# Projections of q, k and v from f16 halves with scaled weights, from chunk 4 on

**Profiler page.** One profiled execution on the slowest core, in us unless ns is written; L12 is line 12 of the kernel. 1 busy time (PEld: TensorE's weight loads), 2 busy tenths in 40 slices (PEclk: granted clock), 3 DMA queues, 4 the chain that ended last, 5 costly groups with the idle time before them and its releaser, 6 DMA issues.

```text
span 947.6 us, 17768 instructions
## 1 busy us (share of the span) xinstructions
PE 931.2 (98%) x6382; PEld 555.4 (59%) x6382; DVE 652.5 (69%) x1524; ACT 440.5 (46%) x876; POOL 100.8 (11%) x126
## 2 busy tenths in 40 slices
PE   9999889999999999999999999999999999999997
PEld 6877655665656556565564646555555555555644
DVE  7687889657776767777578585857575857576243
ACT  5677555545544544444434343443434343434232
POOL 0110021102020110202002020201011111101000
PEclk9999999999999999999999999999999999999999
DMA  6442313240512305132130504141414141111010
GB/s 210 123 100 84 63 45 79 54 92 1 123 22 66 78 0 125 19 79 43 36 88 18 106 20 101 23 98 26 96 29 93 32 90 44 22 44 23 1 23 23
DMA packets 29158, 57.90 MB, mean 61 GB/s; under 512 B 7616, under 2 KB 10432, under 8 KB 29120
## 3 DMA queue, kind: packets, MB, share of 16 engines
q1 hardware_dynamic: 26960, 49.54, 21.3%
q0 software_dynamic: 2160, 7.87, 5.3%
HBM read 24.35 MB, written 16.25 MB: 43 GB/s over the span
## 4 chain that ended last, share of the span: by engine, by line
PE 89%; DVE 6%; ACT 2%; SPq 1%; DMA 1%; issue 1%; ACTq 0%; DVEq 0%
PE ffp L406 38%; PE wp L406 17%; PE acc L406 15%; PE yp L406 13%; PE acc L461 2%; PE wp L510 2%; PE yp L490 1%; PE wp L424 1%; SPq L330 1%; DMA xa<-x 1%; DVE den L1190 1%; ACT xn L783 1%; DVE h_lo L1038 1%; ACT q_all L798 0%; DVE att L1174 0%
## 5 line engine op out<-in xcount | busy, mean ns | idle before, releaser
L406 PE MATMUL ffp<-h_hi,w 128*128 128x512 f16 x704 | 267.3, 380 | 0.0
L406 PE MATMUL ffp<-h_lo,w 128*128 128x512 f16 x704 | 266.8, 379 | 0.0
L1038 DVE SCALAR_TENSOR_TENSOR h_lo<-ffp,h_hi 128x512 f16<-128x512 f32 x152 | 104.0, 688 | 146.8 <-ACT h_hi L840 146.6
L840 ACT ACTIVATE h_hi<-ffp 128x512 f16<-128x512 f32 x152 | 90.1, 592 | 161.8 <-PE ffp L406 161.6
L406 PE MATMUL acc<-h_hi,w 128*128 128x512 f16 x320 | 121.4, 379 | 0.0
L406 PE MATMUL acc<-h_lo,w 128*128 128x512 f16 x320 | 121.3, 379 | 0.0
L406 PEld LDWEIGHTS ffp<-h_hi,w 128*128 128x128 f16 x704 | 68.8, 98 | 89.0 <-issue 11.3
L406 PEld LDWEIGHTS ffp<-h_lo,w 128*128 128x128 f16 x704 | 69.0, 98 | 77.2
L406 PE MATMUL yp<-w,h_hi 128*128 128x256 f16 x496 | 110.4, 273 | 0.0
L406 PE MATMUL yp<-w,h_lo 128*128 128x256 f16 x496 | 110.2, 273 | 0.0
L1543 POOL DMA_DIRECT2D out<-fo x15 | 13.4, 892 | 548.0 <-ACT fo L846 548.0
(11 more groups left out here) (249 smaller groups left out, 1672.5 us busy)
## 6 DMA issues: line engine op xcount, KB each, us to landing
q_dup<-q_all SPq DMA_DIRECT2D x256, 64.0 KB
x1n<-x SPq DMA_DIRECT2D x16, 512.0 KB, 3.4
out<-x1n SPq DMA_DIRECT2D x15, 512.0 KB, 2.8
out<-fo POOLq DMA_DIRECT2D x15, 512.0 KB, 5.4
xa<-x SPq DMA_DIRECT2D x14, 512.0 KB, 3.4
pos_rows<-pos_rows_in SPq DMA_DIRECT2D x16, 256.0 KB, 3.0
h_hi<-k SPq DMA_DIRECT2D x2, 512.0 KB, 8.5
xa<-x SPq DMA_DIRECT2D x2, 256.0 KB, 2.9
```

What stands on the lines that cost most here:

```text
L406: return nc.tensor.matmul(dst, lhs, rhs, start=start, stop=stop)
L840: nc.scalar.activation(dst, hidden_bank(n, second)[:], ACT.Relu).then_inc(s_hh, 1)
L1038: return nc.vector.scalar_tensor_tensor(out=dst, in0=src, scalar=scalar, in1=hi, op0=sign_op, op1=ALU.subtract)
```

**Starting point.**

| | before |
|---|---|
| median of 3 runs | 949.01 us (948.48 to 949.39) |
| the profiled execution's own time | 949.32 us |
| its span | 947.6 us |
| TensorE (PE) busy | 931.2 us, 98% |
| VectorE (DVE) busy | 652.5 us, 69% |
| ScalarE (ACT) busy | 440.5 us, 46% |
| GpSimd (POOL) busy | 100.8 us, 11% |
| mean granted TensorE clock | 0.996 |
| chain that ended last | PE 89%, DVE 6%, ACT 2% |
| issue of a GpSimd store, mean | 0.89 us |
| issue to landing, medians | 2.9 to 8.5 us |

**Computes.**

```python
def _layernorm(x, axis=-1, eps=1e-05):
    m = jnp.mean(x, axis=axis, keepdims=True)
    v = jnp.var(x, axis=axis, keepdims=True)
    return (x - m) / jnp.sqrt(v + eps)

# x: (2, 4096, 256) float32; Wq, Wk, Wv, Wo: (256, 256); 16 heads of 16
q = relu(einsum('ble,fe->blf', x, Wq) + bq)
k = relu(einsum('ble,fe->blf', x, Wk) + bk)
v = einsum('ble,fe->blf', x, Wv) + bv
# per head; sin and cos depend on the position alone
q_ = concatenate([q * sin, q * cos], axis=-1)
k_ = concatenate([k * sin, k * cos], axis=-1)
kv = einsum('nld,nlm->ndm', k_, v)
z = 1.0 / maximum(einsum('nld,nd->nl', q_, k_.sum(axis=1)), 1e-4)
attn = einsum('nld,ndm->nlm', q_, kv) * z[:, :, None]
# attention(x) = attn @ Wo.T + bo
# ffn(x): three products with weights of +1 and -1 (1024, 1024, 256 features),
#         relu and doubling after the first two
x = x + _layernorm(attention(_layernorm(x)))
x = x + _layernorm(ffn(_layernorm(x)))
```

**Patch.** From chunk 4 on, both halves of x and of the weights for q, k and v are f16, the weights multiplied by a power of two. The power is found on the chip: row maxima on VectorE, a round trip through DRAM that puts all of them on every partition, and a chain of small operations. The results are scaled down where q, k and v leave PSUM. Chunks 0 to 3 keep float32r. Some preparations of the feed-forward weights move to later chunks, and x of chunk 4 is loaded ahead of the copies of q of chunk 0.

```diff
 OUT_SCALE = 8.0 / H1_SCALE
-SHARE_BITS = int(np.float32(2.0 / P).view(np.uint32))
+SHARE = 64.0
+FIRST_HALF = 4
+EXPONENT = 0x7F800000
+TINY = 2.0 ** -100
+W_TOP = 2.0 ** 14
+ATT_DOWN = 2.0 ** -9
...
 def shape_tables():
...
         wkv_lo = sb("wkv_lo", [P, KE, 2 * E], F32R)
+        wkvs_hi = sb("wkvs_hi", [P, KE, 2 * E], F16)
+        wkvs_lo = sb("wkvs_lo", [P, KE, 2 * E], F16)
+        wqs_hi = sb("wqs_hi", [P, KE, E], F16)
+        wqs_lo = sb("wqs_lo", [P, KE, E], F16)
         wo_hi = sb("wo_hi", [P, KE, E], F32R)
         wo_lo = sb("wo_lo", [P, KE, E], F32R)
+        w_top = sb("w_top", [P, 4])
...
+        w_up = sb("w_up", [P, 4])
+        w_down = sb("w_down", [P, 4])
...
+        pos_down = sb("pos_down", [P, 2, T, 2])
         bq_col = sb("bq_col", [P, KE])
...
         xn = sb("xn", [P, T, E])
-        xt_hi = sb("xt_hi", [P, KE, CH], F32R)
-        xt_lo = sb("xt_lo", [P, KE, CH], F32R)
+        xt_hi = sb("xt_hi", [P, KE, CH], F16)
+        xt_lo = sb("xt_lo", [P, KE, CH], F16)
         q_all = sb("q_all", [P, KE, L])
...
         zero_w = sb("zero_w", [P, CH], F16)
-        share = sb("share", [P, P], F32R)
-        bkv_hl = sb("bkv_hl", [P, 2 * E], F32R)
+        share = sb("share", [P, P], F16)
+        bkv_hl = sb("bkv_hl", [P, 2 * E], F16)
         hm = sb("hm", [P, 2, KE, PW])
...
         qsc1 = sb("qsc1", [P, 2, KE, CH])
+        with ExitStack() as early:
+            first_x = tuple(tuple(early.enter_context(nc.sbuf_tensor("first_%d_%s" % (n, part), [P, KE, CH], F32R))
+                                  for part in ("hi", "lo")) for n in range(2))
         att = sb("att", [P, KE, CH])
         num_e = sb("num_e", [P, KE, CH])
+        ob = sb("ob", [P, T, E])
+        x2_hi = sb("x2_hi", [P, KE, CH], F16)
+        x2_lo = sb("x2_lo", [P, KE, CH], F16)
         den = sb("den", [P, CH])
...
         x1n = sb("x1n", [P, T, E])
-        ob = sb("ob", [P, T, E])
         low_half, high_half = mask[:, 4:5], mask[:, 5:6]
-        x2_hi = sb("x2_hi", [P, KE, CH], F16)
-        x2_lo = sb("x2_lo", [P, KE, CH], F16)
         h1_hi = sb("h1_hi", [P, KF, CH], F16)
...
         def halves(a):
...
-            return (att_hi, att_lo) if isinstance(a, int) and a == 1 else (xt_hi, xt_lo)
+            return first_x[a % 2] if full(a) else (xt_hi, xt_lo)
+
+        def full(a):
+
+            return isinstance(a, int) and a < FIRST_HALF
...
         def pick(ap, i):
...
             load_x(3)
+            load_x(4)
             load_rows(0, 0)
             load_xr(0)
-            for a in range(4, 6):
-                load_x(a)
+            load_x(5)
+            load_x(6)
             load_rows(1, 1)
-            for a in range(6, NB + 2):
+            for a in range(7, NB + 2):
                 load_x(a)
...
             def project_q(a, banks=wp):
...
                 hi, lo = halves(a)
+                w_hi, w_lo = (wq_hi, wq_lo) if full(a) else (wqs_hi, wqs_lo)
                 for h in range(KE):
                     m = slice(h * P, (h + 1) * P)
-                    passes(banks[h][:], [((wq_hi[:, k, m], wq_lo[:, k, m]), (hi[:, k, :], lo[:, k, :]))
+                    passes(banks[h][:], [((w_hi[:, k, m], w_lo[:, k, m]), (hi[:, k, :], lo[:, k, :]))
                                       for k in range(KE)]).then_inc(s_qp, 1)
...
             def project_kv_biased(a, t, banks):
...
                 dst = banks[t % len(banks)][:]
-                passes(dst, [((xt_hi[:, k, m], xt_lo[:, k, m]), (wkv_hi[:, k, :], wkv_lo[:, k, :]))
+                passes(dst, [((xt_hi[:, k, m], xt_lo[:, k, m]), (wkvs_hi[:, k, :], wkvs_lo[:, k, :]))
                              for k in range(KE)], more=True)
...
                 hi, lo = halves(a)
-                passes(banks[t % len(banks)][:], [((hi[:, k, m], lo[:, k, m]), (wkv_hi[:, k, :], wkv_lo[:, k, :]))
+                w_hi, w_lo = (wkv_hi, wkv_lo) if full(a) else (wkvs_hi, wkvs_lo)
+                passes(banks[t % len(banks)][:], [((hi[:, k, m], lo[:, k, m]), (w_hi[:, k, :], w_lo[:, k, :]))
                                       for k in range(KE)], second=second).then_inc(s_kvp, 1)
...
             def sum_kv(a, t):
...
             project_kv(0, 3, wide)
-            project(1)
-            with pe.Fori(2, NB - 1) as a:
+            for a in range(1, FIRST_HALF):
+                project(a)
+            pe.wait_ge(s_wsl, 2)
+            with pe.Fori(FIRST_HALF, NB - 1) as a:
                 project(a)
...
                     nc.scalar.activation(q_all[:, h, bass.ds(pos * CH, CH)], banks[h][:], ACT.Relu,
-                                         bias=bq_col[:, h:h + 1]).then_inc(s_q, 1)
+                                         bias=bq_col[:, h:h + 1], scale=1.0 if full(a) else w_down[:, 2:3]
+                                         ).then_inc(s_q, 1)
...
             def keep_even(c):
...
                 kv_t = banks[t % len(banks)]
-                nc.scalar.activation(k_f[:, t, :], kv_t[:, 0:E], ACT.Relu).then_inc(s_kr, 1)
+                nc.scalar.activation(k_f[:, t, :], kv_t[:, 0:E], ACT.Relu, scale=w_down[:, 0:1]).then_inc(s_kr, 1)
                 for s in range(2):
-                    at = pos_cols[:, pos, t, s:s + 1]
+                    at = pos_down[:, pos // 2, t, s:s + 1]
                     nc.scalar.activation(v_f[:, t, :, s, 0:PW], kv_t[:, E:2 * E].rearrange("p (j c) -> p j c", c=PW),
...
             nc.scalar.activation(wo_hi[:], wo_f, ACT.Copy).then_inc(s_whi, 1)
-            nc.scalar.activation(bkv_hl[:], bkv_row[:], ACT.Copy).then_inc(s_bhi, 1)
...
             def project(a):
...
+            def scaled_hi(*parts):
+
+                for dst, src, by in parts:
+                    nc.scalar.activation(dst[:], src, ACT.Copy, scale=by).then_inc(s_wsh, 1)
+
             project(1)
-            with act.Fori(2, NB - 1) as a:
+            project(2)
+            act.wait_ge(s_ws, 10)
+            scaled_hi((wkvs_hi, wkv_f, w_up[:, 0:1]), (wqs_hi, wq_f, w_up[:, 2:3]))
+            project(3)
+            scaled_hi((bkv_hl, bkv_row[:], b_up[:]))
+            with act.Fori(FIRST_HALF, NB - 1) as a:
                 project(a)
...
                     hi, lo = halves(a)
-                    nc.vector.tensor_tensor(lo[:, h, :], banks[h][:], hi[:, h, :].bitcast(F32), ALU.subtract
-                                            ).then_inc(s_xtl, 1)
+                    nc.vector.tensor_tensor(lo[:, h, :], banks[h][:], hi[:, h, :].bitcast(F32) if full(a) else hi[:, h, :],
+                                            ALU.subtract).then_inc(s_xtl, 1)
...
             def bias_kv(a, t, banks):
...
                 dve.wait_ge(s_kvp, a * T + t + 1)
-                nc.vector.tensor_tensor(kv[:, t, :, 0:PW], banks[t % len(banks)][:].rearrange("p (j c) -> p j c", c=PW),
-                                        bkv_row[:].rearrange("p (j c) -> p j c", c=PW), ALU.add).then_inc(s_kv, 1)
+                dst = kv[:, t, :, 0:PW]
+                src = banks[t % len(banks)][:].rearrange("p (j c) -> p j c", c=PW)
+                row = bkv_row[:].rearrange("p (j c) -> p j c", c=PW)
+                if full(a):
+                    nc.vector.tensor_tensor(dst, src, row, ALU.add).then_inc(s_kv, 1)
+                else:
+                    nc.vector.scalar_tensor_tensor(out=dst, in0=src, scalar=w_down[:, 0:1], in1=row,
+                                                   op0=ALU.mult, op1=ALU.add).then_inc(s_kv, 1)
...
             def relu_k(a, t, direct=0):
...
                                         ALU.max).then_inc(s_kr, 1)
+
+            def weight_maxima():
+                nc.vector.tensor_reduce(w_top[:, 0:2], wkv_f.rearrange("p k (s f) -> p s k f", s=2), XY, ALU.max,
+                                        apply_absolute_value=True).then_inc(s_top, 1)
+                for n, w in ((2, wq_f), (3, wo_f)):
+                    nc.vector.tensor_reduce(w_top[:, n:n + 1], w, XY, ALU.max, apply_absolute_value=True
+                                            ).then_inc(s_top, 1)
+                nc.vector.tensor_reduce(b_top[:], bkv_row[:].rearrange("p (s f) -> p s f", s=2), X, ALU.max,
+                                        apply_absolute_value=True).then_inc(s_top, 1)
+
+            def weight_scales():
+
+                dve.wait_ge(s_tops, 16)
+                nc.vector.tensor_reduce(w_max[:], tops.rearrange("p (n c) -> p c n", c=4), X, ALU.max).then_inc(s_ws, 1)
+                dve.wait_ge(s_top, 4)
+                dve.wait_ge(s_ws, 1)
+                nc.vector.scalar_tensor_tensor(out=w_max[:, 0:2], in0=b_top[:], scalar=1.0 / P, in1=w_max[:, 0:2],
+                                               op0=ALU.mult, op1=ALU.max).then_inc(s_ws, 1)
+                dve.wait_ge(s_ws, 2)
+                nc.vector.tensor_tensor(w_max[:, 0:1], w_max[:, 0:1], w_max[:, 1:2], ALU.max).then_inc(s_ws, 1)
+                dve.wait_ge(s_ws, 3)
+                nc.vector.tensor_scalar(w_max[:], w_max[:], TINY, None, ALU.max).then_inc(s_ws, 1)
```

(89 more changed lines are left out.)

**Effect.** The edit hardly moved the run time (+0.45%).

| | before | changed |
|---|---|---|
| median | 949.01 us | 953.29 us (952.72 to 954.49, 5 runs) |
| ratio | | 1.0045, 95% interval 1.0034 to 1.0055: slower |
| the profiled execution's own time | 949.32 us | 952.79 us |
| its span | 947.6 us | 951.1 us |
| TensorE busy | 931.2 us | 923.3 us |

What follows compares the result with a forecast made beforehand. TensorE was taken to bound most of the kernel (busy 98% of the span, 89% of the chain). Ten chunks at 0.55 us plus 0.3 us, the early trade cancelling, gave 949.0 - 5.8 = 943.2 us, range 940.8 to 946.6.

Steps and rivals of the forecast that it cites:

- Early in the kernel there is a trade: Opening stage: the earlier load of x of chunk 4 returns about 1.3 us of TensorE time, against added work.
- The two cancel: Opening stage: 1.3 us returned by the earlier load equals 1.3 us delay from reductions, scale arithmetic and scaled halves.
- what a product costs: q, k and v products on TensorE: f16 saves 24 x 0.014 + 12 x 0.017, about 0.55 us a chunk.
- The allowance of 0.3 us in all for such first products: TensorE: a lighter first weight load after each switch saves perhaps 0.3 us more, beside 5.5 us from ten chunks.
- 1.3 us was forecast: Before chunk 4: TensorE loses about 1.3 us while VectorE waits 2.84 us for x; the earlier load returns it.
- The scales, which were to cost as much: Chunk 2: a reduction and dependent small operations, about 3 us, plus the DRAM round trip, delay the kernel 1.3 us.
- 2.2 us for four chunks: Opening stage: its share of the f16 saving, counted at 0.55 us a chunk; ten chunks give 5.5 us.
- 0 and 5.8 us were forecast: Whole kernel: the early trade cancels; f16 products save 5.5 us and lighter first weight loads 0.3 us.
- The path to a slower kernel: Maxima's round trip: two transfers at 8.5 us plus 0.9 us issue bring scales near 45.4, not 34.6 us; about 953 us.
- Chunks 8 and 9: Two of the twelve changed chunks: the chain runs through VectorE there, so no f16 saving is counted.

**Why the prediction was wrong.**

The changed kernel took 953.29 us where 943.2 us (940.8 to 946.6) was forecast, slower instead of faster. The main cause is a wait that the forecast did not have: x of chunk 7 came about 10 us late, because its load stood in SyncE's queue behind the sixteen copies of q of chunk 1, and these behind an operation that the change had moved. With that one load moved ahead of the copies and nothing else changed, the kernel took 942.97 us.

**The step that failed** is the account of the opening stage: "Early in the kernel there is a trade", the earlier load of x of chunk 4 against the added work on VectorE, "The two cancel". It treated moved operations as time on their engine alone, and did not name this one; the account of the change speaks of moved preparations of the feed-forward weights, and it is none of them. The product of q by the odd positions of chunk 0 went from chunk 3 to chunk 5, from 49.13 to 67.79 us. Its 1.3 us on VectorE are not what it cost. It is also the last reader of the tile of position rows: until it is done, the rows of chunk 1 cannot be loaded, and the queue issues nothing behind them. The queue waited 9.8 us for it, took 10.4 us to issue the sixteen copies, from 69.53 to 79.89 us, and started the load of x of chunk 7 at 79.94 us. VectorE was idle for 10.29 us and TensorE for 9.48 us.

Of these two times in the queue, it is the second that was paid. The tile of x was free for chunk 7 only at about 68.7 us, so most of the 9.8 us would have passed in any order; in the kernel with the load ahead it was issued at 68.19 us. In the kernel before, the copies were issued from 50.88 to 61.24 us, mostly while the loads of x had to wait for that tile anyway: VectorE waited 1.07 us for the load behind them, x of chunk 6, and TensorE did not. The moved product took them out of that slack and put them where the next load was due.

Three more runs pin this down. The product moved to chunk 4 gave 945.63 us and a wait of 2.87 us. The new order of loads and the later odd products in float32r alone, with no scales and no f16, gave 957.19 us and a wait of 9.27 us; with the load of chunk 7 ahead of the copies as well, that kernel took 947.61 us.

**The clock** added a part that the forecast did not have. After the 9.48 us of idle time TensorE was granted 0.62 of full speed on average from 90 to 95 us, between the levels of 1.2 and 2.4 GHz, and the transposes and sums there took 3.73 us instead of 2.26: some 1.5 us of the loss. By the Trainium skill, "TensorE: Matmul & The Clock Gate", section "What's actually happening", the array runs at half rate once it has been idle; this stretch agrees in kind, with a mean of 0.62 and 1.00 after it.

**Right in the main: what a product costs.** The forecast said that f16 brings the distance between products of 512 columns from 0.230 to 0.233 us down to 0.216 us, 0.55 us in a chunk. Measured in the chunks between feed-forward products: 0.74 us in a chunk (the distance to the kernel before went from 7.23 to 6.49 and 5.73 us). Twelve q products gave 0.31 us, of which 0.11 us is the first distance after the small k/v sum products. The allowance of 0.3 us in all for such first products was too small: 0.74 - 0.55 = 0.19 us was gained beyond the forecast in each of these chunks, and the first q product is 0.11 us of it; the rest was not traced. The Trainium skill, "TensorE: Matmul & The Clock Gate", section "Back-to-back issue gap", gives 512 / 2.4 + 2.5 = 216 ns for an isolated product of 512 columns, and about 131 ns for products in a sustained stream. The f16 rows here are such a stream and have 0.216 us, the first figure; the second did not hold in this case. The same page of the Trainium skill, section "Weight-path perf modes — Fast Weight Load (FWL) and DoubleRow", has full-width weights that are not FP32 load about twice as fast; the weight loads of the projections agree, 97 to 99 ns in f16 against 187 to 194 ns in float32r.

**Near in sum, wrong in its parts: the rest of the opening stage.** Counted from the first k/v product of chunk 0, chunk 4 started after 42.7 us in the kernel before and after 41.3 us in both float32r kernels with the earlier load of x of chunk 4: 1.4 us were won, and 1.3 us was forecast. The scales, which were to cost as much, did not delay chunk 4: the first reduction that needs the round trip through DRAM ran at 34.67 us, right behind the operation before it, and chunk 4 started after 41.1 us. A wait came one chunk later. With the load of chunk 7 ahead, chunk 5 starts at 62.34 us in f16 and at 62.38 us in float32r, as x of chunk 5 landed only at 52.95 and 52.77 us, in both behind the copies of q of chunk 0; TensorE stood idle for 0.92 us before it in f16. From the first k/v product of chunk 0 to the closing of the first sum it was 86.8 us in the kernel before, 85.4 us in float32r with the load of chunk 7 ahead and 85.0 us in f16 with it. So f16 with its scales was worth some 0.5 us there, where 2.2 us for four chunks had been forecast.

**Luck.** The f16 kernel with the load of chunk 7 ahead took 942.97 us, beside the forecast of 943.2 us, but not by the forecast's terms. Against the kernel before (949.16 us beside these runs) it gained 1.55 us by the new schedule with that load ahead, as the float32r kernel shows, and 4.64 us by f16; 0 and 5.8 us were forecast.

**The path to a slower kernel** that the forecast named was a slow round trip of the maxima, with a delay of 10.8 us and a time of about 953 us. The delay and the time came out at about that size, but from another cause: nothing waited for the round trip.

**Chunks 8 and 9** were counted as nothing, and that held: from the closing of the first sum to the first feed-forward product f16 took 36.97 us and float32r 37.02 us, both with the load of chunk 7 ahead. With the late load it was 36.35 us in f16 and 36.2 us in float32r.

**What to carry to other kernels.**

Before moving an operation, write down which buffer it is the last to read, and which queue stands behind the transfer that refills that buffer: its own duration may be the smallest part of its price. In a queue that issues in order, place a load that an engine will wait for ahead of anything that waits for a semaphore, or check for each such wait that what releases it has not moved. Ask also what the queue does while it would wait anyway: work that is free there is paid in full elsewhere. When one patch mixes a gain in arithmetic with a new schedule, run the schedule alone: here the new order of loads and of the odd products alone cost 8.0 us (957.19 against 949.16 us), and the arithmetic gained 3.9 us (953.29 against 957.19 us).

**What the runs showed of the hardware.**

- Issue time was a real cost in this kernel: sixteen copies of 64 KB were issued in 10.36 us, 0.65 us each, on SyncE, one after another. The Trainium skill, "DMA: Bandwidth & Descriptors", section "Issuing engines are not separate DMA queues", says that starting transfers from several engines saves only the sequencer's time, "which is usually small relative to the DMA itself". In this row it was not small: the load behind the copies landed 3.53 us after its issue and had waited 10.4 us for its turn. Issuing the copies from another engine was not tried.
- The first 512-column q product of chunk 11, behind the small k/v sum products, had 0.34 us to the next in float32r and 0.23 us in f16.
- Products of 512 columns stood 0.230 to 0.233 us apart in float32r and 0.216 us in f16, both at a granted clock of 1.00.
